# Attention: three blocks of output products in two units, and maxima over 512 columns in single banks

**Trace summary.** The page is one execution under the profiler, slowest core; times in us unless marked ns, Lnnn a source line. Parts: engine busy times, 40 slices in busy tenths (PEclk is TensorE's granted clock), DMA queues, the critical chain, the costliest instruction groups (busy, mean ns, idle before and its releaser), DMA issues. The chain is left out here.

```text
span 3903.8 us, 76145 instructions
## 1 busy us (share of the span) xinstructions
PE 3751.1 (96%) x31366; PEld 1950.6 (50%) x31366; DVE 3315.4 (85%) x3513; ACT 2728.3 (70%) x4940; POOL 450.1 (12%) x395
## 2 busy tenths in 40 slices
PE   8799899999999999999999999999999859999998
PEld 6487333333333333333333333333335638888887
DVE  6566799999999999999999999999984847756664
ACT  2454688888888888888888888888886522223332
POOL 0133200000000000000000000000002314102323
PEclk9899899999999999999999999999999979999999
DMA  4810322022122022112202112210013010104332
GB/s 142 235 31 17 111 29 29 6 32 28 11 25 34 10 20 29 20 13 25 32 6 32 28 10 26 33 10 7 10 30 84 1 50 31 32 21 131 78 79 39
DMA packets 301691, 157.87 MB, mean 40 GB/s; under 512 B 218397, under 2 KB 273507, under 8 KB 298800
## 3 DMA queue, kind: packets, MB, share of 16 engines
q1 hardware_dynamic: 289072, 142.49, 19.3%
q0 software_dynamic: 12288, 10.70, 1.7%
HBM read 86.46 MB, written 64.18 MB: 39 GB/s over the span
## 5 line engine op out<-in xcount | busy, mean ns | idle before, releaser
L1208 ACT ACTIVATE probs<-attention_scores_t_sums 128x512 f32<-128x512 f32 x4096 | 2216.6, 597 | 283.0 <-PE attention_scores_t_sums L1132 202.5
L1242 DVE TENSOR_REDUCE max_parts<-attention_scores_q_sums 128x1 f32<-128x1024 f32 x1008 | 1226.0, 1223 | 25.1 <-PE attention_scores_q_sums L1126 20.6
L1242 DVE TENSOR_REDUCE attention_max_parts<-attention_scores_q_sums 128x1 f32<-128x1024 f32 x992 | 1209.3, 1224 | 16.2 <-PE attention_scores_q_sums L1126 11.4
L1132 PE MATMUL attention_scores_t_sums<-q_operand,k_operand 50*128 50x512 f32 x2048 | 753.2, 446 | 14.2 <-ACTq L1222 14.0
L1132 PE MATMUL attention_scores_t_sums<-attention_q_operand,attention_k_operand 50*128 50x512 f32 x2048 | 752.0, 445 | 0.0
L1126 PE MATMUL attention_scores_q_sums<-attention_k_operand,attention_q_operand 48*128 48x512 f32 x2048 | 745.4, 443 | 0.0
L1126 PE MATMUL attention_scores_q_sums<-k_operand,q_operand 48*128 48x512 f32 x1952 | 712.2, 444 | 0.0
L1141 PE MATMUL attention_o_psum_sums<-probs,attention_v_heads 128*32 128x256 f32 x8208 | 655.6, 392 | 3.5 <-ACT o_parts L1204 0.4
L1141 PE MATMUL attention_o_psum_sums<-probs,v_heads 128*32 128x256 f32 x8192 | 654.4, 391 | 3.2
L1126 PEld LDWEIGHTS attention_scores_q_sums<-attention_k_operand,attention_q_operand 48*128 48x128 f32 x2048 | 301.6, 185 | 421.4 <-DVE attention_max_parts L1242 183.1
L1126 PEld LDWEIGHTS attention_scores_q_sums<-k_operand,q_operand 48*128 48x128 f32 x1952 | 288.3, 185 | 403.6 <-DVE attention_max_parts L1242 171.9
(11 more groups left out here) (321 smaller groups left out, 4616.4 us busy)
## 6 DMA issues: line engine op xcount, KB each, us to landing
o_other_half<-o_parts SPq DMA_DIRECT2D x130, 64.0 KB, 2.0
expert_rows<-attention_empty_rows SPq DMA_DIRECT2D x16, 516.0 KB, 5.6
v_scratch<-value_chunk SPq DMA_DIRECT2D x16, 512.0 KB, 5.1
w_whole<-in_L_ffn_ew SPq DMA_DIRECT2D x8, 1024.0 KB, 7.3
experts_w_whole<-in_L_ffn_ew SPq DMA_DIRECT2D x8, 1024.0 KB, 5.4
q_operand<-q_scratch SPq DMA_DIRECT2D x24, 256.0 KB, 4.8
k_operand<-k_scratch SPq DMA_DIRECT2D x24, 256.0 KB, 6.4
attention_q_operand<-q_scratch SPq DMA_DIRECT2D x24, 256.0 KB, 4.8
```

Source lines behind the costliest of these rows:

```text
L1132: nc.tensor.matmul(ST[bank_n][:, :], KOP[b][64 * h:64 * h + ROWS + 2, kt * P:(kt + 1) * P], QOP[b][64 * h:64 * h + ROWS + 2, c * CH:(c + 1 ...
L1208: nc.scalar.activation(PR[:, tile, :], ST[bank_n][:, :], ACT.Exp).then_inc(st_free, 1)
L1242: nc.vector.tensor_reduce(MPART[par][:, h, u // 4, u % 4:u % 4 + 1], SA[h][:, :], AX.X, ALU.max)\
```

**Starting point.**

| what | value |
|---|---|
| median of three runs | 3906.01 us |
| lowest and highest | 3903.76 and 3909.84 us |
| profiled execution: its time (the lowest of the three), its span | 3903.76 us, 3903.8 us |
| TensorE busy (matmul) | 3751.1 us, 96% |
| VectorE busy | 3315.4 us, 85% |
| ScalarE busy | 2728.3 us, 70% |
| busy from 1000 to 2000 us: PE, DVE, ACT | 997.48, 983.32, 882.60 us |
| granted TensorE clock from 1000 to 2000 us | 1.00 |

**Computes.**

```python
dot = jnp.einsum('bqhs,bkhs->bhqk', queries, keys)
attn = jax.nn.softmax(dot, axis=-1)
out = jnp.einsum('bhqk,bkhs->bqhs', attn, values).reshape(b, t, e)
return out @ W_unify + b_unify
```

**Patch.** The maxima scores go to four tensors of one bank, each with its own reduction over 512 columns and its own release to TensorE; each maximum of 1024 columns becomes two partial maxima, so `MPART` has 8 in place of 4 per query tile. In even units the output products of the unit before still form two blocks of 256 queries, after the second and the fourth pair of maxima part and tile; in odd units they form one block of 512 queries after the third. At the end of the stage before, the 16 partial maxima handed over are copied, not reduced in twos.

```diff
--- before.py
+++ after.py
@@ -887,9 +887,8 @@
                                             ALU.max, negate=True).then_inc(neg_ready, 1)
                 if i == ITEMS - 1:
                     dve.wait_ge(sa_free, i + 1)
-                    nc.vector.tensor_reduce(lead.MPART[:, :, 0:2, :].rearrange("p h q k -> p h (q k)"),
-                                            LM[:, :, 4:6, :, :].rearrange("p h q k j -> p h (q k) j"), AX.X, ALU.max)\
-                        .then_inc(neg_ready, 1)
+                    nc.vector.tensor_copy(lead.MPART[:, :, 0:2, :].rearrange("p h q k -> p h (q k)"),
+                                          LM[:, :, 4:6, :, :].rearrange("p h q k j -> p h (q k j)")).then_inc(neg_ready, 1)
 
             def body(n, k, first, last):
                 if not first:
@@ -944,14 +943,14 @@
         VH = [lead.VH, sb("v_heads1", [P, NT, 2, 32])]
         PR, DEN, RD = outs.PR, outs.DEN, outs.RD
         O4, OB = outs.O4, outs.OB
-        MPART = [sb("max_parts0", [P, 2, 4, 4]), lead.MPART]
+        MPART = [sb("max_parts0", [P, 2, 4, 8]), lead.MPART]
         NEG = sb("neg_max", [P, 2, 4])
         ZERO = sb("zero", [P, 2, 4])
         MS = [sb(f"neg_max_split{b}", [P, 2, 2, 4], F32R) for b in range(2)]
         EMPTY = sb("empty_rows", [P, 4, ROW])
 
         ST = [ps(f"scores_t{b}") for b in range(NB)]
-        SA = [ps(f"scores_q{h}", [P, 2 * CH]) for h in range(2)]
+        SA = [ps(f"scores_q{b}") for b in range(4)]
         OP = ps("o_psum")
 
         filled = sem("probs_filled")
@@ -961,8 +960,7 @@
         v_in = [sem(f"v_heads_in{b}") for b in range(2)]
         st_ready = sem("scores_t_ready")
         st_free = sem("scores_t_used")
-        sa_ready = [sem(f"scores_q_ready{h}") for h in range(2)]
-        sa_free = [sem(f"scores_q_reduced{h}") for h in range(2)]
+        sa_ready, sa_free = sem("scores_q_ready"), sem("scores_q_reduced")
         neg_ready = sem("neg_max_ready")
         msplit = sem("neg_max_split_done")
         max_out = sem("neg_max_written")
@@ -975,6 +973,8 @@
         recip_out = sem("recip_den_out")
         block = ph.block()
         LOAD = 12 * 16
+        LOW, HIGH, ALL = slice(0, CH // 2), slice(CH // 2, CH), slice(0, CH)
+        BLOCKS = ({(0, 1): LOW, (1, 1): HIGH}, {(1, 0): ALL})
 
         def bank(r, u, t):
             return (FIRST + r * ROUND + 4 * u + t) % NB
@@ -1114,18 +1114,14 @@
 
         @block.tensor
         def _(pe):
-            def max_scores(h, b, c, u, s):
+            def max_part(h, j, b, c, u, s):
 
                 qt = c * 4 + u // 4
-                pe.wait_ge(sa_free[h], s + 1)
-                return [(SA[h][:, j * CH:(j + 1) * CH], QOP[b][64 * h:64 * h + ROWS, qt * P:(qt + 1) * P],
-                         KOP[b][64 * h:64 * h + ROWS, (2 * (u % 4) + j) * CH:(2 * (u % 4) + j + 1) * CH])
-                        for j in range(2)]
-
-            def max_part(operands, h, j):
-                mm = nc.tensor.matmul(*operands[j], start=True, stop=True)
-                if j == 1:
-                    mm.then_inc(sa_ready[h], 1)
+                key = (2 * (u % 4) + j) * CH
+                pe.wait_ge(sa_free, 4 * s + 2 * h + j + 1)
+                nc.tensor.matmul(SA[2 * h + j][:, :], QOP[b][64 * h:64 * h + ROWS, qt * P:(qt + 1) * P],
+                                 KOP[b][64 * h:64 * h + ROWS, key:key + CH], start=True, stop=True)\
+                    .then_inc(sa_ready, 1)
 
             def score_tile(h, b, c, kt, used, bank_n):
                 pe.wait_ge(st_free, used)
@@ -1133,15 +1129,15 @@
                                  QOP[b][64 * h:64 * h + ROWS + 2, c * CH:(c + 1) * CH], start=True, stop=True)\
                     .then_inc(st_ready, 1)
 
-            def pv_half(b, u, exps, side):
+            def pv_part(b, u, exps, queries):
+
                 pe.wait_ge(st_free, NB + exps)
-                queries = slice(side * (CH // 2), (side + 1) * (CH // 2))
                 for t in range(4):
                     h, kt = 1 - t // 2, 2 * u + t % 2
                     mm = nc.tensor.matmul(OP[32 * (2 * h + t % 2):32 * (2 * h + t % 2) + 32, queries], VH[b][:, kt, h, :],
-                                          PR[:, u % 4 * 4 + t, queries], start=(u == 0 and side == 0),
-                                          stop=(u == U - 1 and side == 1))
-                if side == 1:
+                                          PR[:, u % 4 * 4 + t, queries], start=(u == 0 and queries.start == 0),
+                                          stop=(u == U - 1 and queries.stop == CH))
+                if queries.stop == CH:
                     mm.then_inc(pv_done, 1)
 
             def unit(i, r, u, last):
@@ -1158,27 +1154,27 @@
                 if has_tiles and t_unit == 0:
                     pe.wait_ge(mrow_loaded[t_round % 2], i * (64 * NQ) + 64 * (t_round // 2 + 1))
                 for half in range(2):
-                    operands = max_scores(half, sb_, sc, s_unit, g * U + u + LEAD) if has_max else None
                     for j in range(2):
                         if has_max:
-                            max_part(operands, half, j)
+                            max_part(half, j, sb_, sc, s_unit, g * U + u + LEAD)
                         if has_tiles:
                             t = 2 * half + j
                             n = count(i, r, u, t)
 
                             used = n + 1 if (r, u, t) != (0, 0, 0) else n + NB
                             score_tile(1 - half, tb, tc, 2 * t_unit + j, used, bank(r, u, t))
-                    if half == 0 and u == 1:
-                        pe.wait_ge(o_copied, g + 1)
-                        if r % NQ == 0:
-                            pe.wait_ge(v_in[r // NQ % 2], (i + 1) * 16)
-                    pv_half((r - (u == 0)) // NQ % 2, (u - 1) % U, count(i, r, u - 2, 3) + 1, half)
+                        if (half, j) in BLOCKS[u % 2]:
+                            if u == 1:
+                                pe.wait_ge(o_copied, g + 1)
+                                if r % NQ == 0:
+                                    pe.wait_ge(v_in[r // NQ % 2], (i + 1) * 16)
+                            pv_part((r - (u == 0)) // NQ % 2, (u - 1) % U, count(i, r, u - 2, 3) + 1,
+                                    BLOCKS[u % 2][half, j])
 
             pe.sem_inc(loaded[0], LOAD)
             pe.sem_inc(v_in[0], 16)
             pe.sem_inc(mrow_loaded[0], 64)
-            for h in range(2):
-                pe.sem_inc(sa_ready[h], LEAD)
+            pe.sem_inc(sa_ready, 4 * LEAD)
             for t in range(FIRST):
                 score_tile(1 - t // 2, 0, 0, t % 2, t + 1, t % NB)
             pe.wait_ge(ones_in, 48)
@@ -1193,8 +1189,7 @@
                         unit(i, r, u, last)
 
             halves(body)
-            for side in range(2):
-                pv_half(1, U - 1, count(NP // 2 - 1, HALF - 1, U - 2, 3) + 1, side)
+            pv_part(1, U - 1, count(NP // 2 - 1, HALF - 1, U - 2, 3) + 1, ALL)
 
         @block.scalar
         def _(act):
@@ -1230,22 +1225,21 @@
         @block.vector
         def _(dve):
             nc.vector.memset(PR[:, 12:16, :], 1.0).then_inc(filled, 1)
-            for h in range(2):
-                dve.sem_inc(sa_free[h], LEAD + 1)
+            dve.sem_inc(sa_free, 4 * LEAD + 4)
             dve.sem_inc(neg_ready, 1)
             dve.sem_inc(pv_done, 3)
             dve.sem_inc(recip_out, 32)
 
             def reduce_unit(par, u, s):
-                for h in range(2):
-                    dve.wait_ge(sa_ready[h], s + 1)
-                    nc.vector.tensor_reduce(MPART[par][:, h, u // 4, u % 4:u % 4 + 1], SA[h][:, :], AX.X, ALU.max)\
-                        .then_inc(sa_free[h], 1)
+                for b in range(4):
+                    h, part = b // 2, 2 * (u % 4) + b % 2
+                    dve.wait_ge(sa_ready, 4 * s + b + 1)
+                    nc.vector.tensor_reduce(MPART[par][:, h, u // 4, part:part + 1], SA[b][:, :], AX.X, ALU.max)\
+                        .then_inc(sa_free, 1)
 
             def negative_max(par, s, splits):
 
-                for h in range(2):
-                    dve.wait_ge(sa_free[h], s + 2)
+                dve.wait_ge(sa_free, 4 * s + 8)
                 dve.wait_ge(msplit, 2 * splits)
                 nc.vector.tensor_reduce(NEG[:, :, :], MPART[par][:, :, :, :], AX.X, ALU.max, negate=True)\
                     .then_inc(neg_ready, 1)
@@ -1950,7 +1944,7 @@
 
     def __init__(self, sb, under):
         self.Q, self.K = sb("q_operand0", [P, T], F32R), sb("k_operand0", [P, T], F32R)
-        self.ONE, self.MPART = sb("ones_rows", [2, CH], F32R), sb("max_parts1", [P, 2, 4, 4])
+        self.ONE, self.MPART = sb("ones_rows", [2, CH], F32R), sb("max_parts1", [P, 2, 4, 8])
         with ExitStack() as values:
             self.VC = [under(f"value_chunk{k}", [P, HEADS // 2, TC // 2, 2, 32], values) for k in range(2)]
         self.VH = sb("v_heads0", [P, NT, 2, 32])
```

**Forecast.** The prediction took VectorE and TensorE as tied in attention, then VectorE alone as the limit: 4000 x (0.690 + 0.006) = 2784 us in place of 2476.6 us, +307 us, giving 4212 us, 8 times in 10 between 4165 and 4250.

**Outcome.** Run time went down by 1.3%.

The changed kernel takes 3857.67 us (median of four runs, 3850.35 to 3860.13) against 3907.93 us. The ratio is 0.9869, with a 95% interval of 0.9854 to 0.9884: 1.3% faster, where the prediction had 8% slower. The profiled execution has a span of 3857.2 us, against 3903.8 us before.

A forecast was written before the change was run, and what follows sets the result against it.

The forecast's parts named there:

- The cost of a short reduction: VectorE in attention: 4000 reductions over 512 columns at 0.690 + 0.006 us take 2784 us, +307 us.
- The tie of the two engines: Attention before the change: VectorE and TensorE both take 1.23 us a half unit, wait alternately, neither has slack.
- What TensorE saves: TensorE in attention: one of four output blocks goes, only its fixed part saved; need between 2.17 and 2.46 us a unit.
- The other side: Attention: fixed 155 ns overlap, VectorE about 2.2 us a unit, TensorE 0.07 us shorter, near 3840 us; faster 0.05.
- TensorE's slack and its clock: TensorE in attention: will have gaps, but enough slack that a little loss of its clock would not show.

**Why the prediction was wrong.**

The main cause of the measured 50 us: TensorE set the pace before the change (4.92 us for two units), the new order lowered its need to 4.60 us, and VectorE, with 8 x 0.601 = 4.81 us, became the limit. TensorE's side is shown by the old kernel with every reduction cut to half its columns, which took 3905.84 us, no less; VectorE's by the changed kernel with the same cut, which fell to 3782.26 us. Attention's products ran 45.3 us shorter in the trace (2541.4 to 2496.1 us), of 46.6 us in the span.

The forecast was 4212 us, with 4165 to 4250 us as the range. Step by step:

- **The cost of a short reduction.** The forecast took the length of one instruction, 0.69 us, added 6 ns between two, and multiplied by 4000: 2784 us for VectorE, 307 us more than before. This is the step that failed. Of the 155 ns that it held every instruction to pay, about 80 ns run under the instruction in front. In the changed kernel the reduction lasts 681 ns, but 2016 of them are busy for 1212.5 us, 0.601 us each. Over 4000 reductions the error is 4000 x (0.696 - 0.601) = 380 us, more than the whole forecast loss. With the new banks and the old blocks the kernel took 3910.56 us, ratio 1.0000 (0.9988 to 1.0011): doubling the reductions alone cost nothing. The Trainium skill, "Vector Engine (DVE) Microarchitecture Reference", section 5.2, gives about 75 ns of fixed cost per instruction after queue overlap, measured there on integer streams; here 0.601 us less 512 columns at (1.13 - 0.60) / 512 = 1.035 ns leaves 71 ns, so the runs agree.
- **The tie of the two engines.** The forecast read equal periods of 1.23 us as two full engines. The periods were equal because VectorE followed TensorE. Halving the columns of every reduction in the old kernel left it at 3905.84 us (ratio 0.9995, 0.9981 to 1.0008), and TensorE's own pieces add up to its period: four groups of scores of 0.66 us and four blocks of 0.57 us, 4.92 us for two units. A reduction over 1024 columns needs 1.13 us when the next is ready (three steps in 4.62 less 1.22 us, in the kernel with the new blocks and the old banks), so VectorE had about 8% to spare. The forecast could not see it, because the full length of one reduction, 1.224 us, happened to be almost TensorE's period of 1.23 us.
- **What TensorE saves.** The forecast bounded its need by 2.17 and 2.46 us a unit, which holds (2.30 us). But its case for the faster side allowed a saving of 0.07 us a unit, by the fixed part of one block, and gave no row for that number. It is 0.16 us: 4.92 to 4.60 us for two units. One block of 1.00 us in place of two of 0.57 us gives 0.14 of the 0.32 us. The rest is the scores: a block taken out joins those around it, and three pairs in one group take 0.90 us where two take 0.66 us.
- **The other side.** The rival in the forecast, overlapping fixed costs, is what happened in kind. Its 3840 us, 18 us from the measured time, is luck: it had VectorE at 2.2 us a unit (2.40 measured) and TensorE at 2.39 (2.30), and so the wrong engine at the end. VectorE sets it, at 4.81 us for two units. With the changed kernel's reductions cut to half their columns the time fell to 3782.26 us (ratio 0.9672), and with the first head's two maxima reduced by one instruction (VectorE 4.66 us for two units) to 3809.80 us (ratio 0.9744, 0.9728 to 0.9761).
- **The two halves of the change need each other.** That the forecast did not ask. The new blocks without single banks took 4207.77 us (ratio 1.0767): the long block stands between the two halves of one maximum, VectorE idles 0.88 us in every two units and TensorE waits for it afterwards. With single banks VectorE works on the half that is there. By coincidence this is near the forecast 4212 us, for another reason.
- **TensorE's slack and its clock.** The forecast gave TensorE gaps, and enough slack that a little loss of its clock would not show. The slack is small, 0.21 us in two units (4.81 less 4.60), and the granted clock stayed at 1.00 from 500 to 2900 us, as before the change, so the time says nothing of what a loss would cost.

What stays open: the six other combinations of order and banks that moved or repeated the long block took 3973.93 to 4187.42 us. The waits name the three banks for tiles (a fourth tile waits 0.45 us for ScalarE) and, when those were four, the three for maxima (0.31 us for VectorE); that these waits are the whole loss is not shown. Whether four of each would let one long block in every unit pay was not tried, since the kernel has seven banks for scores.

**What to carry to other kernels.**

For an engine that works back to back, price an instruction by busy time over count where the next one was ready, never by the mean length of one; and when two engines show the same period, lighten the work of one and see whether the time moves. Split a buffer where the producer's order splits it and join it where it doesn't: here whole pairs save VectorE 0.07 us each, but a pair that is released or filled late costs more than that (3950.41 us with three pairs in two units, against 3809.80 us with the two that are not late). Lengthening a block is worth its fixed cost only if the buffers on both sides last through it; of the orders tried here only one was faster than short blocks.

**What the runs showed of the hardware.**

- Reductions from PSUM overlap by 80 to 90 ns when the next one is ready: 681 ns long and 0.601 us apart over 512 columns, 1.22 us long and 1.13 us apart over 1024. Where each waited for its data they were 692 ns long and took 692 ns. With the new banks and the old blocks, where TensorE set the pace, they were 684 ns long and 0.613 us apart, with hardly a wait in the trace.
- Taking work from TensorE can cost far more than it frees. With half of the columns of output products left out, the old kernel took 4910.1 us in place of 3907.4 us: the granted clock stood at 0.50 (1.2 GHz) through attention, where it had been 1.00 (2.4 GHz) with the full products. The changed kernel with the same cut took 4700 us in three executions at a mean granted clock of 0.63 and 3833.88 us in one at 0.969. The fall came while TensorE did nothing for 14 us between two stages, in the kernels with full products as well. With those the clock was back at 1.00 less than 35 us after the fall; with the shorter ones it stayed at 0.50 through attention, though TensorE showed as busy all the time.
- A wait named for one engine may be no wait at all: before the change the trace names VectorE as the releaser of 343.4 + 342.1 us of idle weight loading between 500 and 2900 us, and halving the columns of VectorE's reductions left the time unchanged.
